# First pair's rows, context tile and weights of cross-attention prepared inside self-attention's last turns

## What was changed

The diff has four parts. The places of `w_first`, `w_second` and `in4` are fixed ahead of self-attention, on top of tensors of self-attention that are out of use by then, and self-attention's tensors are put in another order for it. The context tile of the first pair is loaded, and the first pair's rows are normalised, in turns B-1 to B+1. ScalarE splits the high halves of weights 0, 1 and 2 there, VectorE the low half of weight 0. In turn B, the last four sums of squares stand ahead of the add.

```diff
+    def late_places(self, nc):
...
+        with ExitStack() as ctx:
+            self.w_first = ctx.enter_context(nc.sbuf_tensor("w_first", [P, E * EW], F32R))
+            self.w_second = ctx.enter_context(nc.sbuf_tensor("w_second", [P, E * EW], F32R))
+            self.in4 = ctx.enter_context(nc.sbuf_tensor("in4", [P, XG, W], F32))
...
+    def late_tensors(self, nc, ctx):
+
+        ctx.enter_context(nc.sbuf_tensor("late_space", [P, 2 * E * EW + XG * W], F32))
...
+    def split_cross_hi(self, act, n):
+        raw, hi, lo = self.cross_weight(n)
+        self.nc.scalar.copy(hi, raw).then_inc(self.cw_hi_done, 1)
+
+    def split_cross_lo(self, dve, n):
+        raw, hi, lo = self.cross_weight(n)
+        dve.wait_ge(self.cw_hi_done, n + 1)
+        self.nc.vector.tensor_tensor(lo, raw, hi.bitcast(F32), ALU.subtract).then_inc(self.cw_done, 1)
...
# self-attention, SyncE
+                if it.rep == B - 1:
+
+                    PlanTurn(jobs, B - 2).wait_filled(sp_, "v")
+                    sp_.wait_ge(decay_raw, B)
+                    sp_.sem_inc(c_free, 1)
+                    sp_.dma_start(sh.in4[:, 0:2, 0:D], ctx_x.rearrange("(n two) t d -> n t two d", two=2)[0]).then_inc(sh.c_in, 16)
...
# self-attention, ScalarE
                     take_yT(it, 1)
+                if it.rep == B + 1:
+                    sh.split_cross_hi(act, 1)
+                    sh.split_cross_hi(act, 2)
                 if rows:
                     take_turn(it, 2)
...
                     take_rows(it, 3)
+                if it.rep == B - 1:
+                    act.wait_ge(cross_raw_in, 48)
+                    sh.split_cross_hi(act, 0)
...
# self-attention, VectorE; first_stats is bn_stats, bn_aggr and the 1e-5 of sequences 0 and 1,
# first_rows writes their normalised rows into in4
                 if cur:
                     weigh(it, 2)
+                if it.rep == B:
+                    for g in range(4):
+                        spread(it, 1, g)
+                    first_stats()
+                if it.rep == B + 1:
+                    first_rows()
+                    sh.split_cross_lo(dve, 0)
                 if out:
                     bank = it.filled(dve, "wproj")
                     xp = x_sb[:, it.at(1, -2), :]
                     nc.vector.tensor_tensor(xp, xp, bank[:, 0:D], ALU.add).then_inc(x_added, 1)
-                if rows:
+                if rows and it.rep < B:
                     for g in range(4):
                         spread(it, 1, g)
...
# self-attention, GpSimd, end of the turn
+                if it.rep == B:
+                    pool.wait_ge(first_vpe_done, 1)
+                    nc.gpsimd.tensor_tensor(sh.first_rstd[:], sh.first_vpe[:], pow_half[:, 0:2], ALU.pow).then_inc(first_rstd_done, 1)
...
# cross-attention: the prologue's load of the context, its statistics and rows are gone
-            act.wait_ge(raw_in, 48)
...
-            split_high(0)
...
                 if it.kind == "pro":
-                    for n in range(1, 4):
-                        split_high(n)
+                    act.wait_ge(late_in, 16)
+                    sh.split_cross_hi(act, 3)
...
-                if it.kind == "pro":
-                    split_low(0)
...
                 if it.kind == "pro":
-                    for n in range(1, 4):
-                        split_low(n)
+                    for n in range(1, 3):
+                        sh.split_cross_lo(dve, n)
...
                 if it.nxt:
                     take_k(it, 1)
+                if it.kind == "pro":
+                    sh.split_cross_lo(dve, 3)
```

More of the change, by code:

```diff
@@ L220, in __init__, with cross_weight @@
         self.xg_in = [self.sem(f"xg_in{i}") for i in range(XG)]
-    def late_tensors(self, nc, ctx):
+        self.c_in, self.cw_hi_done, self.cw_done, self.c_xn_done = (
+            self.sem(n) for n in ("c_in", "cw_hi_done", "cw_done", "c_xn_done"))
+        self.first_bn6, self.first_bn2 = sb("first_bn6", [P, 2, 6]), sb("first_bn2", [P, 2, 2])
+        self.first_vpe, self.first_rstd = sb("first_vpe", [P, 2]), sb("first_rstd", [P, 2])
+    def late_places(self, nc):
         with nc.sbuf_tensor("w2_raw", [P, E * EW], F32) as self.w2_raw:
             pass
-        self.w_first = ctx.enter_context(nc.sbuf_tensor("w_first", [P, E * EW], F32R))
-        self.w_second = ctx.enter_context(nc.sbuf_tensor("w_second", [P, E * EW], F32R))
-        self.in4 = ctx.enter_context(nc.sbuf_tensor("in4", [P, XG, W], F32))
+        with ExitStack() as ctx:
+            self.w_first = ctx.enter_context(nc.sbuf_tensor("w_first", [P, E * EW], F32R))
+            self.w_second = ctx.enter_context(nc.sbuf_tensor("w_second", [P, E * EW], F32R))
+            self.in4 = ctx.enter_context(nc.sbuf_tensor("in4", [P, XG, W], F32))
         self.w1_hi = self.w_second
+    def late_tensors(self, nc, ctx):
+        ctx.enter_context(nc.sbuf_tensor("late_space", [P, 2 * E * EW + XG * W], F32))
+    def cross_weight(self, n):
+        cols = slice(2048 * n, 2048 * n + 2048)
+        return self.raw[:, cols], self.w_first[:, cols], self.w_second[:, cols]
+    def split_cross_hi(self, act, n):
[5 more added lines that the diff above has]
+        self.nc.vector.tensor_tensor(lo, raw, hi.bitcast(F32), ALU.subtract).then_inc(self.cw_done, 1)
     def split_w1_hi(self, act, e):
@@ L455, in finish, with self_attention @@
             pool.wait_ge(sent, 16 * ((sequences - i // 2 + self.buffers - 1) // self.buffers))
-def self_attention(nc, sh, x, w_attn, w_proj, ln_w2, rope_cos, rope_sin, cross_weights, cross_raw_in, cross_late_in,
+def self_attention(nc, sh, x, ctx_x, w_attn, w_proj, ln_w2, rope_cos, rope_sin, cross_weights, cross_raw_in, cross_late_in,
                    xs_dram, xs_cleared):
@@ L473, in sb @@
             return ctx.enter_context(nc.sbuf_tensor(name, shape, dt))
+        wa_hi = sb("wa_hi", [P, KD, G + 8], F32R)
+        wa_lo = sb("wa_lo", [P, KD, G + 8], F32R)
+        t1 = [sb(f"t1_{j}", [P, RH, 2, 32]) for j in range(4)]
+        t2 = [sb(f"t2_{j}", [P, RH, 2, 32]) for j in range(4)]
         until = sb("until", [P, P])
@@ L479, in self_attention @@
         stage = sh.raw[:, 0:KD * (G + 8)].rearrange("p (k n) -> p k n", k=KD)
-        wa_hi = sb("wa_hi", [P, KD, G + 8], F32R)
-        wa_lo = sb("wa_lo", [P, KD, G + 8], F32R)
         wp_stage = sh.raw[:, KD * (G + 8):KD * (G + 8) + 8 * D].rearrange("p (k n) -> p k n", k=8)
@@ L493, in self_attention @@
         xT_lo = sb("xT_lo", [P, KD, P], F32R)
+        gate_all = sb("gate_all", [P, 8, P])
         zero_row = sb("zero_row", [P, W])
-        t1 = [sb(f"t1_{j}", [P, RH, 2, 32]) for j in range(4)]
-        t2 = [sb(f"t2_{j}", [P, RH, 2, 32]) for j in range(4)]
         qkT = [sb(f"qkT_{i}", [P, 12, P]) for i in range(2)]
@@ L505, in self_attention @@
         gate_col = sb("gate_col", [8, P])
-        gate_all = sb("gate_all", [P, 8, P])
         decay = [sb(f"decay_{i}", [P, 8, P]) for i in range(2)]
@@ L521, in self_attention @@
         yT_lo = sb("yT_lo", [P, 8, P], F32R)
+        first_bn6_done, first_bn2_done, first_vpe_done, first_rstd_done = (
+            sem(f"first_{n}_done") for n in ("bn6", "bn2", "vpe", "rstd"))
+        c_free = sem("c_free")
         x_in = [sem("x_in0"), sem("x_in1")]
@@ L960, in centre_v, with first_stats, first_rows @@
                 last.then_inc(vcent_done, 1)
+            def first_stats():
+                for u in range(2):
+                    last = nc.vector.bn_stats(sh.first_bn6[:, u, :], x_sb[:, u, :])
+                last.then_inc(first_bn6_done, 1)
+                dve.wait_ge(first_bn6_done, 1)
+                for u in range(2):
+                    last = nc.vector.bn_aggr(sh.first_bn2[:, u, :], sh.first_bn6[:, u, :])
+                last.then_inc(first_bn2_done, 1)
+                dve.wait_ge(first_bn2_done, 1)
+                nc.vector.tensor_scalar(sh.first_vpe[:].rearrange("p (u o) -> p u o", o=1), sh.first_bn2[:, :, 1:2], 1e-5, None,
+                                        ALU.add).then_inc(first_vpe_done, 1)
+            def first_rows():
+                dve.wait_ge(first_rstd_done, 1)
+                for u in range(2):
+                    last = nc.vector.tensor_scalar(sh.in4[:, 2 + u, 0:D], x_sb[:, u, :], sh.first_bn2[:, u, 0:1],
+                                                   sh.first_rstd[:, u:u + 1], ALU.subtract, ALU.mult)
+                last.then_inc(sh.c_xn_done, 1)
             for it in jobs.turns(dve, LOOP):
@@ L1146, in sb @@
             return ctx.enter_context(nc.sbuf_tensor(name, shape, dt))
-        w_raw = [sh.raw[:, 2048 * n:2048 * n + 2048] for n in range(4)]
         w_hi = [sh.w_first[:, 2048 * n:2048 * n + 2048] for n in range(4)]
@@ L1177, in cross_attention @@
         oT_lo = [sb(f"oT_lo{u}", [P, 8, P], F32R) for u in range(2)]
-        w_hi_done, w_done, c_in, gate_in, xs_sent = sem("cw_hi_done"), sem("cw_done"), sem("c_in"), sem("gate_in"), sem("xs_sent")
```

(36 more changed lines are left out.)

## The computation

```python
# self-attention, its end, per sequence
y = num / (den[..., None] + 1e-06)
mu = jnp.mean(y, axis=-1, keepdims=True)
var = jnp.mean((y - mu) ** 2, axis=-1, keepdims=True)
y = (y - mu) / jnp.sqrt(var + 1e-09) * ln_w
x = x + y.reshape(B, T, hq * d) @ w_proj
# cross-attention, its start
q = _layernorm(x, axis=-1) @ w_q     # 16 heads of 64
k, v = ctx @ w_k, ctx @ w_v
...
x = x + softmax(q k^T * scale) v @ w_o
x = x + experts(_layernorm(x, axis=-1))
```

## The kernel as it stood

| what | before |
|---|---|
| time, median of 3 runs | 1656.92 us (1654.79 to 1662.92) |
| the profiled execution's own time, and its span | 1658.99 us, span 1657.3 us |
| TensorE matmul busy over the span | 1544.9 us (93%) |
| VectorE, ScalarE, GpSimd busy | 1141.2 (69%), 940.3 (57%), 824.4 us (50%) |
| TensorE busy from 625 to 645 us, granted clock | 19.73 of 20 us, 1.00 |
| TensorE busy from 665 to 685 us, granted clock | 10.39 of 20 us, 0.66 and 0.69 |
| TensorE busy from 690 to 700 us, granted clock | 4.02 of 10 us, 0.74 and 0.50 |
| TensorE busy from 710 to 740 us, granted clock | 28.82 of 30 us, 1.00 |

### Its profile

The page is one execution under the profiler, slowest core; times in us unless marked ns, Lnnn a source line. Parts: engine busy times, 40 slices in busy tenths (PEclk is TensorE's granted clock), DMA queues, the critical chain, the costliest instruction groups (busy, mean ns, idle before and its releaser), DMA issues. The chain is left out here.

```text
span 1657.3 us, 40011 instructions
## 1 busy us (share of the span) xinstructions
PE 1544.9 (93%) x12564; PEld 1405.2 (85%) x12565; DVE 1141.2 (69%) x2708; ACT 940.3 (57%) x2280; POOL 824.4 (50%) x760
## 2 busy tenths in 40 slices
PE   4789999999999999599999999999899889999995
PEld 3689999999999998589999898988788768888884
DVE  4877778777777886377777777778877664333453
ACT  3567777777777776344444444444455665645442
POOL 2578888778888887322222222222245663622221
PEclk7799999999999999699999999999999899999998
DMA  5111111211111121120000000000011432422553
GB/s 192 52 62 45 45 45 49 62 46 45 45 45 45 45 56 57 39 83 8 7 6 6 6 13 6 6 6 8 7 39 40 135 106 74 128 70 63 151 165 130
DMA packets 67669, 92.72 MB, mean 56 GB/s; under 512 B 7818, under 2 KB 56334, under 8 KB 67600
## 3 DMA queue, kind: packets, MB, share of 16 engines
q1 hardware_dynamic: 57904, 72.55, 14.8%
q0 software_dynamic: 6816, 16.86, 2.8%
q10 hardware_dynamic: 2880, 2.43, 0.4%
HBM read 59.67 MB, written 33.97 MB: 57 GB/s over the span
## 5 line engine op out<-in xcount | busy, mean ns | idle before, releaser
L1713 POOL TENSOR_TENSOR p<-p,rden 128x512 f32<-128x512 f32 x128 | 131.3, 1048 | 366.9 <-DVE rden L1564 366.9
L1046 POOL TENSOR_TENSOR t<-t 128x384 f32<-128x384 f32 x128 | 153.2, 1207 | 46.7 <-DVE t L881 46.2
L2077 DVE TENSOR_TENSOR hT_lo<-ring,hT_hi 128x512 fp32r<-128x512 f32 x78 | 53.9, 691 | 162.3 <-ACT hT_hi L1989 159.0
L2155 POOL DMA_INDIRECT ys_dram<-y_out,idx_at x78 | 77.9, 999 | 171.1 <-ACT y_out L2001 166.5
L633 PE MATMUL ring<-wa_lo,xT_hi 128*128 128x384 f32 (+2 forms) x320 | 125.9, 393 | 20.5 <-ACT qkT L785 15.1
L665 PEld LDWEIGHTS ring<-v,aT 128*128 128x128 f32 x1024 | 123.7, 192 | 2.1 <-DVE yT_lo L904 1.1
L1446 ACT COPY pT<-ring 128x512 f32<-128x512 f32 x128 | 69.1, 591 | 96.2 <-PE ring L1338 96.1
L665 PE MATMUL ring<-v,aT 128*128 128x65 f32 x1024 | 122.2, 272 | 1.2 <-ACT aT L764 0.9
L1052 POOL TENSOR_TENSOR f_sb<-var_y,pow_half 128x8 f32<-128x8 f32 x64 | 113.7, 1776 | 14.2 <-DVE var_y L911 14.2
L634 PE MATMUL ring<-wa_hi,xT_lo 128*128 128x384 f32 (+2 forms) x320 | 115.0, 360 | 0.0
L635 PE MATMUL ring<-wa_hi,xT_hi 128*128 128x384 f32 (+2 forms) x320 | 115.0, 359 | 0.0
(11 more groups left out here) (244 smaller groups left out, 5369.9 us busy)
## 6 DMA issues: line engine op xcount, KB each, us to landing
gate_all<-gate_dram SPq DMA_DIRECT2D x32, 512.0 KB, 4.3
in<-xs_dram SPq DMA_DIRECT2D x78, 129.0 KB, 2.1
xs_dram<-zero_row SPq DMA_DIRECT2D x26, 258.0 KB, 4.5
pair<-ys_dram SPq DMA_DIRECT2D x20, 256.0 KB, 2.9
in<-in_ctx SPq DMA_DIRECT2D x16, 256.0 KB, 2.7
w_raw<-in_w SPq DMA_DIRECT2D x8, 512.0 KB, 5.5
x_sb<-in_x SPq DMA_DIRECT2D x1, 3840.0 KB, 20.6
xs_dram<-zero_row SPq DMA_DIRECT2D x26, 129.0 KB, 4.7
```

The lines of the kernel that those rows point to most:

```text
L1046: nc.gpsimd.tensor_tensor(t1[j][:], t1[j][:], t2[j][:], ALU.add).then_inc(rope_added, 1)
L1713: nc.gpsimd.tensor_tensor(p_sb[i][:], p_sb[i][:], rden[:, i, :].rearrange("p (h o) -> p h o", o=1).to_broadcast([P, 4, P]), ALU.mult).then ...
```

## Forecast, written ahead of the run

A serial chain over all engines was taken to bound the kernel where self-attention drains into cross-attention. 5.9 to 7.4, plus 1.2, less 0.3, gave 6.8 to 8.3 us; choosing 8 gave 1649.0 us, range 1645.0 to 1653.0.

## Timing with the edit

Faster: a run takes 0.57% less time than it did.

The changed kernel took 1647.51 us (median of 9, 1645.01 to 1650.26), the kernel before 1656.25 us (median of 9). The ratio is 0.9943 with a 95% interval of 0.9929 to 0.9956, that is 7.3 to 11.8 us less, 9.4 in the middle; the two medians lie 8.7 us apart.

What follows compares the result with a forecast made beforehand.

Steps and rivals of the forecast that it cites:

- The sums let the last chain start 5.9 us earlier: Drain, turn B: with the sums ahead of the add, GpSimd's second power of the last sequence starts at about 674.3, not 680.15.
- The last projection may run faster by up to 1.5 us: End of the drain: the output projection, about 4.6 us at a clock of 0.60, may take 0 to 1.5 us less.
- The last add comes 5.9 to 7.4 us earlier: Sum of the drain term: self-attention's last add, at 690.29 before, comes 5.9 to 7.4 us earlier.
- New work fits beside the drain: Drain: VectorE's rows and first low half (0.7 and 2.3 us) and ScalarE's two copies (3.7 us) fit beside it.
- Of the prologue's 3.7 us only 1.2 are won: Start of cross-attention: rows are ready, but TensorE waits for gate weights landing 2.3 us after issue, so 1.2 us won.
- The clock behind it stays low as long as before: Behind the prologue's start: the clock, low until 702.6 before, was expected to be low the same again.
- the last low half may cost 0.3 us: Prologue: the last of VectorE's three remaining low halves, now behind the copies of k, may cost 0.3 us.
- some relief of it: Clock after the shorter gap: some relief from the low level, used to choose 8 us out of 6.8 to 8.3.
- The early splits: Drain: weight splits made ahead of the prologue, counted as work that fits, with no gain of their own.
- The feared prolonging of turns B-1 and B+1 by the early copies: Opposite case: early copies and context load hold up these turns, chain grows 4 us to 1661; chance of over 0.5% slower 0.05.

## Afterwards

### Why the prediction was right

The main cause of the gain is the order of VectorE's work in turn B, the last turn but one of self-attention. With the last four sums of squares moved ahead of the add of the output projection, and nothing else, the kernel took 8.3 us less (6.0 to 10.4); the whole change takes 9.4 less; with everything but that move it took 1.3 less (between 0.5 more and 3.1 less). The add waits for the output projection of turn B, and the sums, which need nothing of it, waited with it; behind them hang GpSimd's powers and products, the transposes, the last projection and the barrier. The page PSUM — Partial Sum Buffer of the Trainium skill, section "Engine vs sequencer instructions", says that VectorE's queue is strictly first in, first out; the traces agree, as sums whose inputs lay ready at 673.8 ran at 676.54 behind the add.

The prediction was 1649.0 us, 7.9 below the kernel before at 1656.92, from a drain that is 5.9 to 7.4 us shorter and a prologue that is 1.2 us shorter. The time was 1647.51, in its range. Point by point, with distances counted from the start of VectorE's add in turn B-1 and q for the first projection of cross-attention:

- **The sums let the last chain start 5.9 us earlier.** Right in mechanism, and the size depends on the profile it is held against. GpSimd's power of the last rows starts 15.3 us after the add of turn B-1 in all four kernels that have the sums ahead; the kernel before, profiled three times, has 20.0, 22.4 and 23.4. So it is 4.7 us against the profile that the prediction read and 6.6 against the mean of the three. The prediction had put the power at 674.3, which is 14.2 us after that add. It came 1.1 us later, as in this profile TensorE's products with v in turn B ran at the low clock (3.65 instead of 2.57 us) and the squares were late. So the 5.9 us were too many for that profile, and only the faster projection of the next point brought the term back between its bounds.
- **The last projection may run faster by up to 1.5 us.** It did, by about that much or more: from its start to the add it took 3.1 us instead of 4.6, 5.5 and 4.9 in the three profiles of before, so 1.4 to 2.4 us less. The idle spell right ahead of it is as long as before (1.72 us, before 1.56), but the two before that one, 4.17 and 1.63 us, are gone, and the clock stayed at the high level.
- **The last add comes 5.9 to 7.4 us earlier.** 6.3 us against the first profile, 8.6 against the mean of three. This is the term that was sized too small: the prediction took one profile's clock in turn B, 3.2 us for that projection, for the usual one. It took 4.5 and 5.5 us in the others. The time agrees without deciding it: with the sums moved alone 8.3 us were won, in an interval from 6.0 to 10.4. Since the sums stood behind the add, each of these us was on the path before. With the sums ahead of it most of them are off it: with the sums moved alone that projection took 5.5 us, and the last transposes waited 1.2 us behind it.
- **New work fits beside the drain.** It does. Rows and low half on VectorE (0.73 and 2.29 us) end at 682.94, 0.44 us ahead of the add that was waited for, and the last add came as late as in the kernel without the splits there (23.85 and 23.89 us).
- **Of the prologue's 3.7 us only 1.2 are won, as the gate weights (8 KB) take 2.3 us to land.** 1.6 were won: the transfer took 2.0 us, and the transposes started 2.07 us after the block's first instruction. That this wait was what remained is shown by moving it from the prologue to the turn behind it: then they started 0.05 us after the block's first instruction, and the kernel took 1644.97 us, 2.5 us less again by the medians. For a transfer of any size the page DMA: Bandwidth & Descriptors of the Trainium skill, section "Anatomy of one DMA — SWDGE (gpsimd) path", gives a fixed cost of about 2.0 us, measured on GpSimd's path; the 8 KB here, issued by SyncE, took 1.9 to 2.4 us in eight profiles, which agrees. Of the 1.6 us, about 0.4 went again at the barrier: from the last add to the next block's first instruction it is 1.50 us in the kernel before and with the sums moved alone, and 1.86 in every kernel that prepares the first pair early. What takes them was not looked for.
- **The clock behind it stays low as long as before, and the last low half may cost 0.3 us.** The low clock ended 3.1 us after q's start, where in three profiles of the kernel before it ended 4.6, 3.1 and 4.8 us after; from q to the scores it took 9.95 us, where it was 10.62, 9.97 and 10.78. So the 0.7 us less against the first of them can't be put down to the change. The prediction was of two minds here: it expected the same low clock in this step, and then took some relief of it into the sum to choose 8 us out of 6.8 to 8.3. No run shows such a relief; what the sum lacked was in the drain. VectorE's first maximum started 1.38 us after the scores, where it was 1.21 in all three profiles of before, so the late split cost 0.2 us.
- **The early splits** stood in the prediction only as work that fits. They bring little if anything: with all of them put back into the prologue the kernel took 1648.38 us, 0.9 us more by the medians, which is not clear of the noise, and q started 0.24 us later.

The chances were 0.47 for faster by over 0.5% and 0.48 for a change within 0.5% either way. The measured 0.57%, with an interval from 0.44 to 0.71%, lies just on the faster side of that bound. The feared prolonging of turns B-1 and B+1 by the early copies did not occur: the second power of turn B-1 starts 4.94 us after its add with and without them, and the last projection took 3.1 us to the add with them.

### What to carry to other kernels

Where a software pipeline drains, look in each engine's order for work that stands behind a wait it doesn't need: in steady turns it is hidden behind the busy engine (here TensorE, busy for 25.00 of 25 us from 600 to 625 us before the change), in the last turns it heads the chain. Price such a move by the distance between an instruction's inputs and its start, and take that distance from several profiles when it spans an engine whose clock changes. Before preparing something early, ask which wait comes next: here the rows and four halves of weights were made ready for a start that an 8 KB transfer still held back by 2 us.

### What was not expected of the hardware

One program, profiled three times, ran the same 24 matmuls of turn B in 3.2, 4.5 and 5.5 us, as the step from the low level of the clock (1.2 GHz) to the high one (2.4 GHz) fell ahead of them in the first, among them in the second and not before their end in the third. In q's projection it moved too: in eight profiles of six kernels the low level lasted 3.1 to 6.3 us from its start. The page TensorE: Matmul & The Clock Gate of the Trainium skill, section "What's actually happening", says that the number of matmuls at the low rate differs between runs of one kernel; these three profiles agree.

The clock also fell behind a short idle spell: with the wait for the gate weights moved, TensorE's longest idle spell at the barrier was 1.95 us. The transposes behind it began at a granted clock of 1.00 (682.5 to 683.2 us), and from 683.9 us it was 0.50. The projections from 684.68 us on ran 5.5 us at that level, though TensorE was busy throughout. What made it fall just there is not shown.
